# Global attention with three score banks, exponentials of 512 columns, and row maxima read two banks at a time

## The diff under test

Scores use three banks in rotation, the values bank 3, and the maxima banks 4 to 7. VectorE reduces two banks with one instruction. In the first 118 steps each exponential covers one bank of 512 columns, two to a step; the last ten steps use the maxima's four banks in pairs, with exponentials of 1,024 columns. Eight maximum products are issued before the last value projection, four of them before the last q and k projection; two of VectorE's reductions come before the splitting of the last q and k, and one before the last values. The lead of the maximum products over the steps falls slightly from step to step (the last is issued in step 114 instead of 111), and they may stand ahead of or behind the step's scores. The transposes at the end move from banks 6 and 7 to 2 and 7, and ScalarE casts q before it reads k.

```diff
+EARLY_MAX = 8
+VALUE = 3
+WIDE = STEPS - 10
+TOKENS = (2, 7)
...
         def ring_bank(m):
 
-            return m % 6 if m < maxima_by(0) else 5 + m % 3
+            return 4 + m % 4
...
-        def ahead(n):
-
-            return AHEAD + 2 * n
+        def ahead(h):
+
+            return min(MAXIMA, AHEAD + 2 * (h * (MAXIMA - AHEAD) // (4 * (STEPS - T - 6))))
+
+        def exps_by(n):
+
+            return 2 * min(n + 1, WIDE) + max(0, n + 1 - WIDE)
...
                 for n in range(STEPS + 3):
                     if n < STEPS:
-                        act.wait_ge(S["st_ps"], n + 1)
                         if n >= 8:
                             act.wait_ge(S["pv"], n - 7)
-                        act.activation(pb[:, n % 8], pair(2 * (n % 2)), ACT.Exp).then_inc(S["p"], 1)
+                        if n < WIDE:
+                            for r in range(2):
+                                act.wait_ge(S["st_ps"], 2 * n + r + 1)
+                                act.activation(pb[:, n % 8, HALF * r:HALF * r + HALF], PS[:, (2 * n + r) % 3, :], ACT.Exp)\
+                                    .then_inc(S["p"], 1)
+                        else:
+                            act.wait_ge(S["st_ps"], exps_by(n))
+                            act.activation(pb[:, n % 8], pair(4 + 2 * (n % 2)), ACT.Exp).then_inc(S["p"], 1)
...
-                rest(1)
-                values_in(1)
-                third(1)
                 link(dve.memset(mtop[:], 0.0))
                 dve.memset(hT[64:P, 0:1], 0.0).then_inc(S["hT_late"], 1)
-                for m in range(MAXIMA):
+
+                def maximum(m):
+
                     blk, t, s, hf = max_at(m)
-                    j = 2 * s + m % 2
-                    dve.wait_ge(S["mx_ps"], m + 1)
-                    dve.tensor_reduce(mxp[:, blk % 2, j, t, hf:hf + 1], PS[:, ring_bank(m), :], AX, ALU.max)\
-                        .then_inc(S["mx"], 1)
-                    if m + 1 == maxima_by(blk):
-                        dve.wait_ge(S["mx"], m + 1)
+                    at = ring_bank(m)
+                    dve.wait_ge(S["mx_ps"], m + 2)
+                    dve.tensor_reduce(mxp[:, blk % 2, 2 * s:2 * s + 2, t, hf], PS[:, at:at + 2, :], AX, ALU.max)\
+                        .then_inc(S["mx"], 2)
+
+                maximum(0)
+                maximum(2)
+                rest(1)
+                third(1)
+                maximum(4)
+                values_in(1)
+                for m in range(6, MAXIMA, 2):
+                    maximum(m)
+                    blk = max_at(m)[0]
+                    if m + 2 == maxima_by(blk):
+                        dve.wait_ge(S["mx"], m + 2)
...
-                rows_of(1)
-                project(1)
-                values_of(1)
-                pe.wait_ge(S["vaug"], 2)
-                pe.wait_ge(S["qkf"], 4)
-
                 def maxima(lo, hi):
...
+                rows_of(1)
+                maxima(0, 4)
+                project(1)
+                maxima(4, EARLY_MAX)
+                values_of(1)
+                pe.wait_ge(S["vaug"], 2)
+                pe.wait_ge(S["qkf"], 4)
...
-                        maxima(ahead(n), ahead(n + 1))
+                        maxima(ahead(2 * n), ahead(2 * n + 1))
                         if kt == 0:
                             pe.wait_ge(S["m_row%d" % (blk % 2)], 32 * (blk // 2 + 1))
-                        if n >= 2:
-                            pe.wait_ge(S["p"], n - 1)
+                        if n == WIDE:
+                            pe.wait_ge(S["mx"], MAXIMA)
+                        if 1 <= n < WIDE:
+                            pe.wait_ge(S["p"], 2 * n - 1)
+                        if n >= WIDE + 2:
+                            pe.wait_ge(S["p"], exps_by(n - 2))
                         for s in range(2):
                             for r in range(2):
                                 rows = slice(64 * r, 64 * r + STACK + PIECES_M)
-                                ins = mm(PS[:, 2 * (n % 2) + r, QB * s:QB * s + QB], KS[rows, g, s, P * kt:P * kt + P],
+                                bank = (2 * n + r) % 3 if n < WIDE else 4 + 2 * (n % 2) + r
+                                ins = mm(PS[:, bank, QB * s:QB * s + QB], KS[rows, g, s, P * kt:P * kt + P],
                                          QS[rows, g, s, QB * q4:QB * q4 + QB], tile_position=(64 * r, 0),
                                          skip_group_check=True)
-                        ins.then_inc(S["st_ps"], 1)
-                    if n == STEPS - 12:
+                                if s == 1 and (r == 1 or n < WIDE):
+                                    ins.then_inc(S["st_ps"], 1)
+                        maxima(ahead(2 * n + 1), ahead(2 * n + 2))
+                    if n == STEPS - 8:
                         to_tokens(0)
...
```

More of the change, by code:

```diff
@@ L314, in hT_bank @@
         def hT_bank(l, i):
-            return 6 + i if l == 0 else (1, 6)[i]
+            return i if l == 0 else (1, 6)[i]
         def bc(v, shape, axis):
@@ L626, in project @@
                         .then_inc(S["qkf"], 1)
+                    act.wait_ge(S["qkf"], 2 * hf + 1)
+                    act.copy(qk3[:, 0, 0, cols], qkf[:, 0]).then_inc(S["bf1"], 1)
                     act.wait_ge(S["k_ps"], hf + 1)
@@ L629, in project @@
                         .then_inc(S["qkf"], 1)
-                    for qk in range(2):
-                        act.wait_ge(S["qkf"], 2 * hf + qk + 1)
-                        act.copy(qk3[:, qk, 0, cols], qkf[:, qk]).then_inc(S["bf1"], 1)
+                    act.wait_ge(S["qkf"], 2 * hf + 2)
+                    act.copy(qk3[:, 1, 0, cols], qkf[:, 1]).then_inc(S["bf1"], 1)
                 def second_part(hf):
@@ L703, in _ @@
                             act.wait_ge(S["on_moved"], 128 * g)
-                        act.copy(on[:, HALF * hq:HALF * hq + HALF], PS[:, 4, :]).then_inc(S["on"], 1)
+                        act.copy(on[:, HALF * hq:HALF * hq + HALF], PS[:, VALUE, :]).then_inc(S["on"], 1)
                 for l in range(DEPTH):
@@ L1074, in values_in, with rest @@
                         .then_inc(S["vaug"], 1)
-                def rest(hf):
-                    for qk in range(2):
+                def rest(hf, which=range(2)):
+                    for qk in which:
                         dve.wait_ge(S["bf1"], 2 * hf + qk + 1)
@@ L1150, in token_norm @@
                     dve.wait_ge(S["ot_ps"], i + 1)
-                    v = PS[:, 6 + i, :].rearrange("p (q c) -> p q c", c=32)
+                    v = PS[:, TOKENS[i], :].rearrange("p (q c) -> p q c", c=32)
                     half = T // 2 * GH
@@ L1161, in rows_back @@
                     dve.wait_ge(S["ob_ps"], i + 1)
-                    dve.tensor_copy(o_t[MOVED:P, HALF * i:HALF * i + HALF], PS[MOVED:P, 6 + i, :]).then_inc(S["otn"], 1)
+                    dve.tensor_copy(o_t[MOVED:P, HALF * i:HALF * i + HALF], PS[MOVED:P, TOKENS[i], :]).then_inc(S["otn"], 1)
                 dve.wait_ge(S["on_moved"], 128 * (NGRP - 1))
@@ L1597, in maxima @@
                         if m == 0:
+                            pe.wait_ge(S["ym"], 2 * LOOPS * E)
                             pe.wait_ge(S["qs_early"], 16 * 4)
@@ L1616, in to_tokens @@
                     if i == 0:
-                        pe.wait_ge(S["mx"], MAXIMA)
+                        pe.wait_ge(S["p"], exps_by(WIDE - 1))
                     for t in range(4 * i, 4 * i + 4):
-                        ins = pe.transpose(PS[:, 6 + i, P * (t % 4):P * (t % 4) + P], on[:, P * t:P * t + P], ident[:])
+                        ins = pe.transpose(PS[:, TOKENS[i], P * (t % 4):P * (t % 4) + P], on[:, P * t:P * t + P], ident[:])
                     ins.then_inc(S["ot_ps"], 1)
@@ L1625, in to_rows @@
                     for t in range(4 * i, 4 * i + 4):
-                        ins = mm(PS[MOVED:P, 6 + i, P * (t % 4):P * (t % 4) + P], tok_o[:, 32 * t:32 * t + 32], ident[:],
+                        ins = mm(PS[MOVED:P, TOKENS[i], P * (t % 4):P * (t % 4) + P], tok_o[:, 32 * t:32 * t + 32], ident[:],
                                  tile_position=(0, MOVED))
                     ins.then_inc(S["ob_ps"], 1)
-                maxima(0, 6)
+                maxima(EARLY_MAX, EARLY_MAX + 4)
                 pe.wait_ge(S["xn2"], T)
-                transposes(xn2, 6, None, "hT_ps")
-                maxima(6, maxima_by(0))
+                transposes(xn2, 0, None, "hT_ps")
+                maxima(EARLY_MAX + 4, ahead(0))
                 pe.wait_ge(S["hT"], 2)
                 pe.wait_ge(S["hT_late"], 3)
-                maxima(maxima_by(0), ahead(0))
                 for n in range(STEPS + 3):
@@ L1658, in _ @@
                         blk, k = (n - 3) // T, (n - 3) % T
-                        pe.wait_ge(S["p"], n - 2)
+                        pe.wait_ge(S["p"], exps_by(n - 3))
                         if k == 0 and blk % 2 == 0 and blk:
@@ L1664, in _ @@
                             c = HALF * (j % 2) + QB * (j // 2)
```

(6 more changed lines are left out.)

## The program it belongs to

```python
def _L1_attn_ref(x, rby, Wq, bq, Wk, bk, Wv, bv, Wo, bo, ln_gamma, ln_beta):
    ...
    x = x + _pos_encoding(S, d, yellow)[None, :, :]
    def proj(W, b):
        return (x @ W.T + b).reshape(B, S, N_HEADS, D_K).transpose(0, 2, 1, 3)
    Q, K, V = (proj(Wq, bq), proj(Wk, bk), proj(Wv, bv))
    scale = jnp.sqrt(D_K * (1.0 + TENSION * red))
    logits = jnp.einsum('bhqd,bhkd->bhqk', Q, K) / scale
    scale_matrix = 1.0 + red * 0.1 + blue * 0.05 + yellow * 0.15
    logits = logits * scale_matrix
    attn = jax.nn.softmax(logits, axis=-1)
    out = jnp.einsum('bhqk,bhkd->bhqd', attn, V) * (1.0 + yellow * eps_adaptive)
    ...
```

## Where the time went without the edit

| what | value |
|---|---|
| median of 3 runs | 2490.08 us (2489.07 to 2490.46) |
| the profiled execution's own time | 2490.05 us |
| its span | 2488.1 us |
| PE busy | 2087.6 us (84%) |
| DVE busy | 1937.4 us (78%) |
| ACT busy | 1424.7 us (57%) |
| POOL busy | 600.0 us (24%) |
| chain that ended last, by engine | PE 41%, DVE 37%, ACT 15%, issue 5% |
| share of the chain of the line of the row maxima, L1136 | 18% |

### Profiler output for the unedited kernel

The page is one execution under the profiler, slowest core; times in us unless marked ns, Lnnn a source line. Parts: engine busy times, 40 slices in busy tenths (PEclk is TensorE's granted clock), DMA queues, the critical chain, the costliest instruction groups (busy, mean ns, idle before and its releaser), DMA issues.

```text
span 2488.1 us, 48854 instructions
## 1 busy us (share of the span) xinstructions
PE 2087.6 (84%) x18320; PEld 1228.3 (49%) x18320; DVE 1937.4 (78%) x4231; ACT 1424.7 (57%) x2618; POOL 600.0 (24%) x480
## 2 busy tenths in 40 slices
PE   5997789787799688978789958987788995888876
PEld 3674233556467323355647723336464772334645
DVE  7756997887755799788785579977878458997786
ACT  4343577748334377784733437767563343776765
POOL 2632000432253100134134210021505330004050
PEclk9998899999899799999989969999998996999999
DMA  4002100100000210011000030010100003001010
GB/s 155 1 1 64 41 11 6 34 21 19 18 1 1 77 31 8 15 26 32 16 9 1 1 90 20 7 27 16 32 13 9 1 5 87 20 10 35 5 33 21
DMA packets 63892, 63.25 MB, mean 25 GB/s; under 512 B 22000, under 2 KB 49200, under 8 KB 63152
## 3 DMA queue, kind: packets, MB, share of 16 engines
q1 hardware_dynamic: 60472, 57.27, 9.2%
q10 hardware_dynamic: 3192, 2.90, 0.4%
HBM read 24.68 MB, written 15.01 MB: 16 GB/s over the span
## 4 chain that ended last, share of the span: by engine, by line
PE 41%; DVE 37%; ACT 15%; issue 5%; DMA 1%; SPq 0%; DVEq 0%; ACTq 0%
PE PS L1388 40%; DVE arena L1136 18%; ACT arena L750 9%; DVE arena L1236 2%; DVE s_at L1211 1%; DVE arena L1204 1%; DMA tmp<-xf 1%; ACT arena L697 1%; DVE tmp L1211 1%; PE PS L1406 1%; ACT arena L758 1%; DVE arena L1329 1%; ACT arena L718 1%; ACT tmp L704 1%; ACT arena L720 1%
## 5 line engine op out<-in xcount | busy, mean ns | idle before, releaser
L1388 PE MATMUL PS<-arena 128*32 128x256 f32 (+5 forms) x11328 | 797.6, 325 | 165.5 <-DVE arena L1136 72.2
L1388 PEld LDWEIGHTS PS<-arena 128*32 128x32 f32 (+5 forms) x11328 | 368.6, 118 | 594.9 <-DVE arena L1136 293.0
L1136 DVE TENSOR_REDUCE arena<-PS 128x1 f32<-128x512 f32 x1024 | 639.5, 683 | 18.7 <-PE PS L1388 18.2
L697 ACT ACTIVATE arena<-PS 128x1024 f32<-128x1024 f32 x512 | 519.1, 1028 | 196.7 <-PE PS L1388 196.3
L652 ACT ACTIVATE arena<-PS 128x512 f32<-128x512 f32 x256 | 150.7, 597 | 245.2 <-PE PS L1388 245.0
L1388 PEld LDWEIGHTS PS<-w2e,arena 128*128 128x128 f32 x2048 | 246.0, 192 | 50.0 <-issue 49.7
L1098 DVE TENSOR_TENSOR arena<-PS,arena 128x512 f32<-128x512 f32 x128 | 86.4, 689 | 214.5 <-PE PS L1388 214.1
L1388 PE MATMUL PS<-w2e,arena 128*128 128x128 f32 x2048 | 247.5, 275 | 0.1
L750 ACT ACTIVATE arena<-PS,arena 128x128 f32<-128x128 f32 x512 | 236.4, 626 | 0.0
L503 POOL TENSOR_TENSOR zz<-zz,arena 128x512 f32<-128x512 f32 x104 | 135.1, 1299 | 271.3 <-DVE arena L1098 242.8
L1388 PE MATMUL PS<-wqkv,arena 128*128 128x512 f32 x384 | 176.8, 598 | 21.7 <-ACT arena L732 21.7
(11 more groups left out here) (306 smaller groups left out, 3267.0 us busy)
## 6 DMA issues: line engine op xcount, KB each, us to landing
arena<-arena SPq DMA_DIRECT2D x120, 128.0 KB, 2.3
scr_q<-arena SPq DMA_DIRECT2D x40, 128.0 KB, 2.4
scr_k<-arena SPq DMA_DIRECT2D x40, 128.0 KB, 2.4
arena<-scr_k SPq DMA_DIRECT2D x24, 200.0 KB
arena<-scr_q SPq DMA_DIRECT2D x24, 192.0 KB
scr_m<-arena SPq DMA_DIRECT2D x256, 1.0 KB
x_in<-in_x SPq DMA_DIRECT2D x5, 512.0 KB, 4.7
arena<-scr_m SPq DMA_DIRECT2D x128, 2.0 KB
```

What stands on the lines that cost most here:

```text
L697: act.activation(pb[:, n % 8], pair(2 * (n % 2)), ACT.Exp).then_inc(S["p"], 1)
L1136: dve.tensor_reduce(mxp[:, blk % 2, j, t, hf:hf + 1], PS[:, ring_bank(m), :], AX, ALU.max)\
L1388: return pe.matmul(o, w, v, start=start, stop=stop, **kw)
```

## Measured

Change in run time: -2.6%.

The changed kernel takes 2424.41 us (median of 4 runs, 2423.78 to 2426.07) against 2490.27 us for the kernel before on the same chip: a ratio of 0.9737, 95% interval 0.9721 to 0.9752. That is 65.9 us, 16.5 us a pass on average over the four passes.

The account below looks back on a forecast made before the run. VectorE was taken to bound the steps while maxima last. Pairing about 10 us, early pairs 2.3 and fewer trailing steps 2.8 made 15 us a pass; less 2, about 13, 52 in all: 2438 us, range 2404 to 2480.

Parts of the forecast that it names:

- VectorE bounds the steps at 0.624 us a maximum, two to a step: In the attention, while maxima last, TensorE waits for VectorE and begins a step every 1.25 us, two maxima.
- Pairing saves about 10 us a pass: One reduction of 1,024 columns for two of 512: about 1.17 instead of 1.25 us a pair, over 128 pairs.
- Two pairs of maxima ahead of the attention, 2.3 us a pass: Two pairs of maxima move into VectorE's idle time behind the projection, saving about 2.3 us a pass.
- Three fewer trailing steps, 2.8 us: At the attention's end, maxima run until step 114 instead of 111, so three fewer steps trail: about 2.8 us a pass.
- ScalarE stays just under VectorE's pace, nearer 1.0 us a step: In 118 steps, two 512-column exponentials cost at most 1.19 us, overlapped nearer 1.0, just under VectorE's pace.
- 2 us a pass off for the coupling: Loss of 2 us a pass for three banks coupling TensorE and ScalarE and four early maxima standing before the projection.
- The loop at 1.4 us a step would end each pass 3 us later: Slower case: scores, exponential and handoffs form one loop without slack, 114 steps about 160 us, 2502 us; chance of slower 0.14.

Follow-up runs that it names:

- the constant lead: Against the changed kernel, the lead stays at 34 maximum products and both products of every step stand ahead of its scores: 2435.63 us.

## Review

### Why the prediction was right, and where it was not

The forecast was 2438 us, from 2404 to 2480, and faster; 2424.4 was measured. The direction and the size hold. The main cause of the measured outcome is one that had no term in its sum: the fourth PSUM bank for the maxima. With all other parts of the change but the new score banks and exponentials undone, going from three to four banks took the kernel from 2504.9 to 2462.8 us, 42.1 us. Early maxima, lead and paired reductions together are the other 38.4 us, down to 2424.4; and the score side of the change cost 14.7 us against the kernel before. So 14.7 - 42.1 - 38.4 = -65.8 us. The profiled executions put 31.5 of the bank's 42.1 us between the first and the last exponential of the four passes and 1.8 ahead of them. About 7 of them, and nearly as many of the score side's 14.7, lie in a later stretch that no edit touches and that showed a lower granted clock in the three-bank kernel. So the bank itself is worth 33 to 35 us, still the largest part, and the score side itself costs 7 to 8.

- **VectorE bounds the steps at 0.624 us a maximum, two to a step.** Half right. The step did wait for VectorE, but 0.624 us was not VectorE's own price. With the same single reductions and four banks they follow each other at 0.599, and stalls between them go too. This is the step that failed: the spacing of busy instructions was read as their cost, where it held a handoff between two engines over too few banks. That the reduction waits for a product that comes just in time is shown at the start of the attention, by 0.17 us of idle time before every second one; at the full clock it is inferred from the spacing, 0.61 and 0.64 us in turn.
- **Pairing saves about 10 us a pass.** Oversized. With two single reductions for each pair the changed kernel took 14.6 us more, 3.7 a pass. A part of the 10 belongs to the bank, and a part is cut off because steps in halves do not go under 1.14 us: with half of each bank left unread, the exponentials gained only 1.2 us a pass.
- **Two pairs of maxima ahead of the attention, 2.3 us a pass.** Right: with the early products and reductions moved back behind the projections the kernel took 11.0 us more, 2.7 a pass, ahead of each pass's first exponential.
- **Three fewer trailing steps, 2.8 us.** The size came out by luck. With the old lead, and both products of a step ahead of its scores, the kernel took 11.2 us more, 2.8 a pass. But only 4.9 us of the profiled execution's 12.0 lie in the exponentials, 1.2 a pass; 3.6 are ahead of them, and 3.5 in the later stretch with the lower granted clock.
- **ScalarE stays just under VectorE's pace, nearer 1.0 us a step; 2 us a pass off for the coupling.** ScalarE's own price was about right: the two halves of a step start 0.50 us apart. What was missed is the pace of the loop: the next step's scores wait for the first half, so 16 halved exponentials took 9.13 us, 1.14 a step, and steps without any maximum took 1.14 too, against 0.90 with long exponentials. This loop is now the limit; it is the one named as the strongest way to slower, at 1.14 us a step and not 1.4. The 2 us fit what the score side cost in the attention while VectorE still set the pace: with three maxima banks and only the score side changed, the exponentials took 165.6 us against 163.7.
- **The loop at 1.4 us a step would end each pass 3 us later.** That sum is too small by its own figures: 114 steps of 1.4 us and 14 of 0.935 are 172.7 us, 9.0 more than the 163.7 that the exponentials took before, and an earlier start by 2.3 would not make up for it.

That the 0.624 us were not VectorE's own could be read in the trace of the kernel before too. Its first 24 maxima of a pass go round six banks:

```profile
240.82 14.44 DVE L1136 TENSOR_REDUCE arena<-PS 128x1 f32<-128x512 f32 x24
```

Less the last one's 0.68, that is (14.44 - 0.68)/23 = 0.598 us each.

So the forecast came near by luck in part: a term that was too large, the pairing, stood in for one that was missing, the bank.

Of the reduction's price the Trainium skill (Vector Engine (DVE) Microarchitecture Reference, section 5.2, Measured stream behaviour on trn2) says that ordinary one-source operations take about 1.04 ns a column and some 75 ns an instruction when queued back to back; an estimate from that page, whose streams are 32-bit integers, is 608 ns for 512 columns. The traces lie on both sides of it, the four-bank one 9 ns below and the three-bank one 16 ns above. So it was the kernel's own six-bank row that could tell cost from handoff before any experiment.

The Trainium skill (Perfetto Trace Analysis, Matmuls) also advises that independent groups of products rotate through different banks, so that reading one out overlaps the next group's products. The traces agree, and show how many it takes here: with pairs of products, three banks left 1.46 us a pair at the start and four left about 1.2.

What stays open is how far a fourth score bank would shorten the 1.14 us of a step in halves; no run gave the halves one, as three for scores, one for the values and four for the maxima are all eight. Why the granted clock of the later stretch differs from kernel to kernel is open too.

### What to carry to other kernels

Where a producer writes pairs, give its ring two pairs of banks: with one bank fewer, producer and reader waited in turn here, and the profile showed it only as a slightly longer spacing of busy instructions, 0.624 us instead of 0.599. Compare that spacing with the same instruction elsewhere before taking it for the engine's cost, and look at single records: a mean over a merged row hides that every second start is late. When one engine's work is cut, look for the next loop that is almost as tight: here a further cut of VectorE's reductions by nearly half gave the steps only 1.2 us a pass.

### What was not expected of the hardware

Halved exponentials overlap about as much as long ones: within a step one takes 0.60 us and the next starts after 0.50, while long ones of about 1.02 us follow each other after about 0.92 (five in 4.69 us in the last steps). The mean of 0.57 over sixteen of them is made by the wait between steps. And a stretch that no edit touches took 1.7 us more in some passes of some kernels, in all four with three maxima banks and in two with the constant lead, with a mean granted clock of 0.91 in 20 us of it instead of 1.00. No run shows what makes it fall.
